# A decoder of five stages: end of the context stage, head of the rotary attention and head of the cross attention reordered

**Profile.** One profiled execution on the slowest core, in us unless ns is written; L12 is line 12 of the kernel. 1 busy time (PEld: TensorE's weight loads), 2 busy tenths in 40 slices (PEclk: granted clock), 3 DMA queues, 4 the chain that ended last, 5 costly groups with the idle time before them and its releaser, 6 DMA issues. The chain is left out here.

```text
span 2353.8 us, 30213 instructions
## 1 busy us (share of the span) xinstructions
PE 2216.7 (94%) x12206; PEld 765.4 (33%) x12206; DVE 949.0 (40%) x1488; ACT 1632.9 (69%) x1298; POOL 477.3 (20%) x254
## 2 busy tenths in 40 slices
PE   7999999899989988999899999999999987999899
PEld 3333333344447732222211111111111113222376
DVE  6766677245441266665211111111211105788111
ACT  4899999733333324555599999999999974566533
POOL 0567777300000034676200000000000000000000
PEclk9899999999999988999899999999999996999999
DMA  1000000055653001000100010010000000000010
GB/s 45 5 10 5 5 1 0 16 188 199 218 188 126 18 24 49 1 1 1 47 1 1 1 44 1 1 44 1 1 1 1 1 1 10 1 1 1 22 36 27
DMA packets 29133, 79.04 MB, mean 34 GB/s; under 512 B 3472, under 2 KB 18976, under 8 KB 26928
## 3 DMA queue, kind: packets, MB, share of 16 engines
q1 hardware_dynamic: 15032, 30.75, 4.3%
q0 software_dynamic: 4384, 29.56, 3.6%
q10 hardware_dynamic: 9592, 16.96, 2.0%
HBM read 71.71 MB, written 5.59 MB: 33 GB/s over the span
## 5 line engine op out<-in xcount | busy, mean ns | idle before, releaser
L1974 ACT ACTIVATE crat_E<-banks 128x1536 f32<-128x1536 f32 x536 | 741.5, 1461 | 23.7 <-PE banks L1863 8.3
L1888 PE MATMUL banks<-crat_E,crat_vst 128*32 128x512 f32 (+1 forms) x3264 | 437.3, 608 | 0.5 <-ACT crat_E L1974 0.4
L1863 PE MATMUL banks<-crat_Q,mid_arena 52*128 52x512 bf16 x1600 | 323.2, 387 | 19.6 <-ACT crat_E L1974 15.3
L2008 DVE COPY crat_vst<-all_crossV 128x96 f32<-128x96 f32 x136 | 34.3, 253 | 636.9 <-PE banks L1888 636.7
L585 POOL TENSOR_TENSOR dist_wsum<-dist_wsum,dist_D 128x1024 f32<-128x1024 f32 x88 | 209.3, 2379 | 7.8
L1590 ACT ACTIVATE rotat_E<-banks 128x1024 f32<-128x1024 f32 x128 | 124.0, 1021 | 116.3 <-PE banks L1474 111.5
L440 DVE TENSOR_SCALAR dist_D<-banks,dist_k 128x512 f32<-128x512 f32 x256 | 178.6, 747 | 59.1 <-PE banks L251 59.1
L1863 PEld LDWEIGHTS banks<-crat_Q,mid_arena 52*128 52x128 bf16 x1600 | 59.5, 94 | 435.8 <-ACT crat_E L1974 302.1
L1656 DVE TENSOR_REDUCE rotat_mx<-banks 128x1 f32<-128x512 f32 x256 | 163.6, 686 | 70.1 <-PE banks L1445 68.7
L1590 ACT ACTIVATE lastat_E<-banks 128x1024 f32<-128x1024 f32 x128 | 123.9, 1020 | 87.1 <-PE banks L1466 87.1
L1656 DVE TENSOR_REDUCE lastat_mx<-banks 128x1 f32<-128x512 f32 x256 | 162.6, 685 | 38.6 <-PE banks L1445 35.9
(11 more groups left out here) (279 smaller groups left out, 2844.7 us busy)
## 6 DMA issues: line engine op xcount, KB each, us to landing
mlp_M<-in_mask POOLq DMA_DIRECT2D x28, 800.5 KB, 5.0
mid_arena<-cross_k SPq DMA_DIRECT2D x42, 204.0 KB
mid_arena<-in_rot_tables ACTq DMA_DIRECT2D x8, 1024.0 KB, 16.3
context_C<-in_ctx SPq DMA_DIRECT2D x17, 384.0 KB, 4.3
cross_k<-mlp_kp ACTq DMA_DIRECT2D x17, 288.0 KB, 2.3
mid_wide<-in_experts SPq DMA_DIRECT2D x8, 512.0 KB, 3.5
last_experts<-in_experts SPq DMA_DIRECT2D x8, 512.0 KB, 3.5
mlp_row<-in_mask POOLq DMA_DIRECT2D x1, 3202.0 KB, 11.3
```

The costliest lines, as they stand in the source:

```text
L1863: last = pe.matmul(PS[:, 3 * (at % 2) + k, :], K[s:s + ROWS, 2 * (g % 2) + pair, c * P:(c + 1) * P], Q[s:s + ROWS, 2 * g + pair, qh * HALF ...
L1888: last = pe.matmul(PS[32 * j:32 * j + 32, 6 + ps % 2, :], vst[keys, (ps * STEPS + c // 3) % 3, c % 3, j, :], E[keys, at // 3 % NE, at % 3, ...
L1974: act.activation(flat(E[:, at % NE, :, :]), flat(PS[:, 3 * (at % 2):3 * (at % 2) + 3, :]), ACT.Exp, scale=CROSS_SCALE).then_inc(s_e, 1)
```

**Timings so far.**

| what | before |
|---|---|
| device time, median of 3 | 2353.14 us (2349.37 to 2361.27) |
| the profiled execution | 2355.47 us, span 2353.8 us |
| TensorE / ScalarE / VectorE busy | 2216.7 (94%) / 1632.9 (69%) / 949.0 us (40%) |
| rotary turn on VectorE, line 1231 | 16, mean 1226 ns |
| rotary maxima on VectorE, line 1656 | 256, mean 686 ns |
| split of the cross head on VectorE, lines 1990, 1992, 1996, 1998 | means 743, 748, 427, 751 ns |
| granted TensorE clock, 800 to 842 us / 847.6 to 854.4 us / 842 to 881 us | 1.00 / 0.66 / 0.81 |

**Reference program.**

```python
x = _layernorm(x + _L0_attn_ref(x, ...), axis=-1)            # distance attention
x = _layernorm(x + _L0_xattn_ref(x, ctx_1024, ctx_1024))     # context stage: gelu(x @ ctx.T) @ ctx, 6404 rows
x = _layernorm(x + _L0_ffn_ref(x, ...), axis=-1)             # routed MLP
x = _layernorm(x + _L1_attn_ref(x, ...), axis=-1)            # rotary attention
x = _layernorm(x + _L1_xattn_ref(ctx_1024, ctx_1024, x, mask_1x1xSxS2_ik1, 16, ...), axis=-1)
x = _layernorm(x + _L1_ffn_ref(x, ...), axis=-1)             # plain attention and routed MLP

def _L1_attn_ref(q, Wq, Wk, Wv, Wo):
    xq, xk, xv = rope(q @ Wq), rope(q @ Wk), q @ Wv          # 16 heads of 64, keys and values doubled
    return softmax(xq @ xk.T * 0.5) @ xv @ Wo

def _L1_xattn_ref(values, keys, query, mask, heads, ...):
    energy = jnp.where(mask == 0, -1e20, (query @ Wq) @ (keys @ Wk).T)   # 16 heads of 8
    return softmax(energy / sqrt(128)) @ (values @ Wv) @ Wo.T + bo
```

**Modification.** In the context stage, the comparison of mask tile i, from the third on, stands ahead of the split of the odd step instead of behind it, and the quarters of the next tile may be loaded three products earlier; the split parts lie in a tile that outlives the stage, and ScalarE waits for their last two stores ahead of the rotary loads instead of at the end of the stage. In the rotary attention three products instead of four stand ahead of the loop, and each of the other five is cut into five pieces (four matmuls of the operand, one of the values), one behind each of the first maxima, where before four were issued whole, one ahead of every eight maxima. In the cross attention, two of the four operations that split the first pairs run on ScalarE.

```diff
 # context stage
-        kp = n.sb("kp", [P, 2, 3, W3], BF16)
+        kp = cross["kp"].rearrange("q (a b c) -> q a b c", b=3, c=W3)
...
-                        pool.wait_ge(s_h, 2 * RING * t + 4 + q)
+                        pool.wait_ge(s_h, 2 * RING * t + 1 + q)
...
                 rest(4, 0)
                 look(1)
-                with dve.Fori(2, NT) as i:
+                rest(5, 1)
+                look(2)
+                rest(6, 0)
+                with dve.Fori(3, NT) as i:
+                    look(i)
                     rest(2 * i + 1, 1)
-                    look(i)
                     rest(2 * i + 2, 0)
...
-                for b in range(2):
-                    act.wait_ge(s_st[b], 16 * ((STEPS + 1 - b) // 2) + 16)
+                cross["stored"] = [16 * ((STEPS + 1 - b) // 2) + 16 for b in range(2)]
 # RotaryTiles.early
+        for b in range(2):
+            eng.wait_ge(self.cross["s_st"][b], self.cross["stored"][b])
 # RotaryOperands
-    AHEAD = 4
+    AHEAD = 3
     STEPS = 2 * GROUPS - AHEAD
+    LOOKS = 8 * GROUPS
+    PIECES = 5
+    def place(self, u):
+        i = max(s for s in range(self.STEPS) if s * self.LOOKS // self.STEPS <= u)
+        return self.AHEAD + i, u - i * self.LOOKS // self.STEPS
+    def piece(self, pe, i, k):
+        PS, pre, o = self.PS, self.pre, self.ORDER[i]
+        if k < 4:
+            eo, h = k // 2, k % 2
+            if i and h == 0:
+                pe.wait_ge(self.s_ta, 2 * i - 1 + eo)
+            last = pe.matmul(PS[:, k, :], pre.W[:, o, eo * P:(eo + 1) * P], half(self.x, h), start=True, stop=True)
+            if h:
+                last.then_inc(self.s_eo, 1)
+            return
         if i >= 2:
             pe.wait_ge(self.s_vals, i - 1)
         pe.matmul(PS[:, 6 + i % 2, :], self.x[:, i * P:(i + 1) * P], pre.wv[:, :], start=True, stop=True
                   ).then_inc(self.s_prod, 1)
+    def tensor(self, pe, u):
+        i, k = self.place(u)
+        if k < self.PIECES:
+            self.piece(pe, i, k)
+    def vector(self, dve, u):
+        i, k = self.place(u)
+        if k in (1, 3):
+            self.turn(dve, i, k // 2)
 # tiled_attention, TensorE and VectorE
-                each = LOOKS // operands.STEPS
-                for i in range(operands.STEPS):
-                    operands.tensor(pe, i)
-                    for at in range(i * each, (i + 1) * each):
-                        look(at)
+                for at in range(LOOKS):
+                    look(at)
+                    operands.tensor(pe, at)
...
-                        if ps == 0 and u % (LOOKS // operands.STEPS) == 0:
-                            operands.vector(dve, u * operands.STEPS // LOOKS)
                         reduce(ps, u)
+                        if ps == 0:
+                            operands.vector(dve, u)
 # cross_main, ScalarE
-                for h in range(2):
-                    act.wait_ge(s_qn, h + 1)
-                    act.activation(half(qa, h), PS[:, 6 + h, :], ACT.Abs).then_inc(s_qa, 1)
+                act.wait_ge(s_qn, 1)
+                act.activation(half(qa, 0), PS[:, 6, :], ACT.Abs).then_inc(s_qa, 1)
+                for p in range(2):
+                    act.wait_ge(s_piece, p + 1)
+                    act.activation(p0[:, p, :], PS[:, 4 + p, :], ACT.Identity, bias=tiles.rows[:, 0:1]).then_inc(s_part, 1)
+                for p in range(2):
+                    act.wait_ge(s_left, p + 1)
+                    act.activation(p1[:, p, :], rest[:, p, :], ACT.Copy).then_inc(s_part, 1)
+                act.wait_ge(s_qn, 2)
+                act.activation(half(qa, 1), PS[:, 7, :], ACT.Abs).then_inc(s_qa, 1)
 # cross_main, VectorE
-                    split(4 + p, p, p, 0)
+                    dve.wait_ge(s_part, p + 1)
+                    dve.scalar_tensor_tensor(rest[:, p, :], p0[:, p, :], tiles.rows[:, 1:2], PS[:, 4 + p, :], ALU.mult, ALU.add
+                                             ).then_inc(s_left, 1)
+                for p in range(2):
+                    dve.wait_ge(s_part, p + 3)
+                    dve.wait_ge(s_left, p + 1)
+                    dve.scalar_tensor_tensor(half(Q[:, p, :], 0), p1[:, p, :], tiles.rows[:, 2:3], rest[:, p, :], ALU.mult,
+                                             ALU.add).then_inc(s_q, 1)
```

More of the change, by code:

```diff
@@ L757, in context_mlp @@
         s_rest = n.sem("rest")
-        s_st = [n.sem("st0"), n.sem("st1")]
+        s_st = cross["s_st"]
         def steps(eng, body):
@@ L1166, with __init__ @@
 class RotaryTiles:
-    def __init__(self, nc, ctx, a, arena, wo2):
+    def __init__(self, nc, ctx, a, arena, wo2, cross):
         n = Names(nc, ctx, "rotpre")
-        self.a = a
+        self.a, self.cross = a, cross
         self.W = arena.take([2 * GROUPS, 2 * P])
@@ L1208, in scratch @@
         self.A = E[:, 0:2, :, :].rearrange("q i (e h) t -> q i e (h t)", h=2)
-    def product(self, pe, i):
+    def place(self, u):
+        i = max(s for s in range(self.STEPS) if s * self.LOOKS // self.STEPS <= u)
+        return self.AHEAD + i, u - i * self.LOOKS // self.STEPS
+    def piece(self, pe, i, k):
         PS, pre, o = self.PS, self.pre, self.ORDER[i]
[L1212 to L1215, removed]
+        if k < 4:
+            eo, h = k // 2, k % 2
+            if i and h == 0:
                 pe.wait_ge(self.s_ta, 2 * i - 1 + eo)
-            for h in range(2):
-                last = pe.matmul(PS[:, 2 * eo + h, :], pre.W[:, o, eo * P:(eo + 1) * P], half(self.x, h),
-                                 start=True, stop=True)
-            last.then_inc(self.s_eo, 1)
+            last = pe.matmul(PS[:, k, :], pre.W[:, o, eo * P:(eo + 1) * P], half(self.x, h), start=True, stop=True)
+            if h:
+                last.then_inc(self.s_eo, 1)
+            return
         if i >= 2:
@@ L1224, in product, with turn @@
                   ).then_inc(self.s_prod, 1)
[L1226 to L1232, removed]
+    def turn(self, dve, i, eo):
+        dve.wait_ge(self.s_eo, 2 * i + eo + 1)
+        if i >= 2:
+            dve.wait_ge(self.s_sum, i - 1)
+        dve.tensor_tensor(self.A[:, i % 2, eo, :], self.PS[:, 2 * eo:2 * eo + 2, :].rearrange("q a b -> q (a b)"),
+                          self.pre.C[:, self.ORDER[i], eo, :], ALU.mult).then_inc(self.s_ta, 1)
     def tensor_first(self, pe):
+        pe.wait_ge(self.pre.s_in, self.pre.LOADED)
         for i in range(self.AHEAD):
-            self.product(pe, i)
+            for k in range(self.PIECES):
+                self.piece(pe, i, k)
         pe.wait_ge(self.s_cast, 2)
-    def tensor(self, pe, i):
-        self.product(pe, self.AHEAD + i)
+    def tensor(self, pe, u):
+        i, k = self.place(u)
+        if k < self.PIECES:
+            self.piece(pe, i, k)
     def tensor_done(self, pe):
@@ L1248, in vector_first @@
         for i in range(self.AHEAD):
-            self.turn(dve, i)
-    def vector(self, dve, i):
-        self.turn(dve, self.AHEAD + i)
+            for eo in range(2):
+                self.turn(dve, i, eo)
+    def vector(self, dve, u):
+        i, k = self.place(u)
+        if k in (1, 3):
+            self.turn(dve, i, k // 2)
     def scalar(self, act):
@@ L1278 @@
 class PlainOperands:
-    STEPS = 1
     def __init__(self, nc, ctx, PS, x, weights, Q, K, Qb, Kb, vst, wproj, sel, rows):
@@ L1818, in cross_main @@
         s_xp, s_xc, s_o, s_on, s_y, s_dve, s_rl = (n.sem(k) for k in ("xp", "xc", "o", "on", "y", "dve", "rl"))
+        s_part, s_left = n.sem("part"), n.sem("left")
         def flat(t):
@@ L2342, in decoder @@
                  "kaux": nc.dram_tensor("cross_kaux", (4, KPAD), BF16).ap()}
[L2343 to L2346, removed]
+        cross["s_st"] = [n.sem("st0"), n.sem("st1")]
         with ExitStack() as mid:
@@ L2350, in decoder @@
             wo = m.sb("wo", [P, HALF])
+            cross["kp"] = wide[:, 2:4, :].rearrange("q a t -> q (a t)").bitcast(BF16)[:, 0:2 * 3 * 3 * P]
+            with ExitStack() as early:
+                context = ContextTiles(nc, early, a)
+                layer_norm(nc, PS, "ln1", center, onesd, x, x, Y=6, bias=cols[:, 0:1], early=context)
+                context_mlp(nc, PS, x, a, 6, cross, context)
             experts = ExpertTiles(m, wide[:, 0:2, :], wo[:, 0:320], a["small0"], a["experts0"])
@@ L2360, in decoder @@
                 V = r.sb("V", [P, NT, HALF])
-                pre = RotaryTiles(nc, inner, a, Arena(arena), V[:, NT - 2:NT, :])
+                pre = RotaryTiles(nc, inner, a, Arena(arena), V[:, NT - 2:NT, :], cross)
                 routed_mlp(nc, PS, "moe0", x, ident, experts, ACT.Relu, True, early=pre)
```

**Forecast.** TensorE was taken to bound most of the kernel, with the change acting at three seams where it waits: context +1, rotary head -9, cross head -1.6, about -9.5 us, giving 2343.5 us, range 2336 to 2352.

**Outcome.** New time over old: 0.9967, so close to no change.

The changed kernel took 2347.05 us (median, 2338.74 to 2353.01) against 2353.69 us of the kernel before in the same comparison (2349.25 to 2361.27). The ratio is 0.9967, 95% interval 0.9957 to 0.9977, so 5.4 to 10.1 us were saved, 7.8 at the ratio itself. The profiled execution took 2348.52 us, its span is 2346.9 us.

What follows compares the result with a forecast made beforehand.

Steps and rivals of the forecast that it cites:

- The late comparison costs what the shorter end gives: Context stage: the shorter end gives some 5 us, the late third comparison delays a product some 6 us; together +1 us.
- a lower clock behind the wait: Context stage: after the product that slips some 6 us, a lower clock adds about 1 us.
- VectorE needs 6.5 us for each product, with waits 7.5, which is 9 us less: Rotary head: 6.4 reduces (4.0 us) and two 1.23 us turns per product; five end at 872 instead of 881.24.
- half the clock through the first maxima: Rotary head, strongest way to slower: pieces take double, five steps 11 us each, head ends at 889; 2361 us.
- About 1.6 us go in the cross head: Cross head: ScalarE does two of four split operations, so about 1.6 us of TensorE's 3.95 us wait go.

**Why the prediction was right, and where its steps missed.**

The forecast was 2343.5 us (2336 to 2352), with a change within half a per cent as the likeliest case. Measured were 2347.05 us, ratio 0.9967: the direction, the range and the likeliest case hold, and 9.5 us forecast stand against 7.8 by the ratio (5.4 to 10.1).

**The main cause.** Most of the gain is made in the head of the rotary attention. From its first product to the reduce of its first maxima it took 60.09 us before (58.99 and 60.12 in two other traces with the old head) and takes 52.22 now. With the rotary edits alone the kernel took 2348.3 us against 2353.36, ratio 0.998 (0.997 to 0.999), and the stretch was 52.22 us as well. More than half of these 7.9 us is TensorE's clock. Before, eight looks (small bf16 matmuls of scores, 0.38 us each, with 0.21 us of idle time between them) stood in front of each block of a product, the granted clock over the head was 0.80, and the blocks took 5.96, 5.40 and 5.17 us instead of 3.60. With a piece behind nearly every look the granted clock over the head is 1.00. A run that left the blocks where they were and put one useless bf16 matmul behind each look also had a granted clock of 1.00, the blocks at 3.60 us and the stretch at 55.49: 4.6 us less without moving any product, 5.7 in the blocks less about 1.1 that the useless matmuls cost. The remaining 3.3 us of the stretch are put down to products that run while VectorE reduces; no run took this part by itself.

**"The late comparison costs what the shorter end gives": held.** The forecast: the mask comparison, moved ahead of a split, comes late because its mask does, a product of TensorE slips some 6 us, and the context stage takes 1 us more. The wait is 7.05 us (5.20 with the context edits alone); from the first mask load to the first rotary product it is 346.68 us, before 346.38. The 1 us that the forecast added for a lower clock behind the wait does not show: TensorE's busy time from the first mask load to the next layer norm is 197.45 us, before 197.37. With the context edits alone the ratio is 0.9995 (0.9983 to 1.0006). That the mask's arrival makes the wait, and not the new order, is shown by a run that loaded only a quarter of each later mask tile and a few columns more: no wait of TensorE for a split, and a stage shorter by 13.4 us than with the context edits and the whole load.

**"VectorE needs 6.5 us for each product, with waits 7.5, which is 9 us less": the number of a step right by luck, the engine wrong, and too much in sum.** A step (one product among six looks) takes 7.47 us. But VectorE is busy 32.59 of 39.40 us and TensorE 37.08: five pieces at 1.37 us each with their looks, and a sixth look of 0.6, set the step on TensorE. The five steps of 7.5 us reach only to the last look. The third step holds a seventh look (8.08 us), and from the last look to the reduce of the maxima another 1.2 us pass; both were left out. So the maxima come 7.9 us sooner, not 9.

**The clock was only named as the way to lose.** The forecast feared half the clock through the first maxima and a time of 2361 us. The traces showed the reverse: the pieces kept the clock up, and it was the old order that let it fall. The forecast set steps at full clock against a measured end (881.24 us) that held the lower one, so the clock's part of the gain stood in its 9 us unseen. That its sum came near is in part luck. The Trainium skill, "TensorE: Matmul & The Clock Gate", section "A second HAM failure mode: psum-queue depth-cycling", tells of a matmul loop through PSUM banks whose short idle times between groups of matmuls make the clock swing between its two levels. This case's trace agrees: with idle gaps of 0.21 us between looks through two banks the clock over the head was 0.80, and 1.00 once the gaps were filled.

**A term that was not in the sum.** Of the 7.9 us only 5.8 reach the first exponential (65.35 to 59.55 us after the first product). The last of the eight casts on ScalarE now starts at 879.64, behind the reduce of the maxima (879.02), where before it started 2.6 us ahead of it, and ScalarE goes on to issue loads and to load its table before it can start the exponential. ScalarE's timeline in the changed kernel:

```profile
879.64 1.06 ACT L1278 ACTIVATE rot_Kb<-rot_K 128x1024 bf16<-128x1024 f32 x1 [1.71 <-POOL rot_K L1288]
...
880.49 4.53 ACTq L1741 DMA_DIRECT2D mid_arena<-cross_k  x6
885.05 1.28 ACT L1577 ACT_TABLE_LOAD   x1 [4.35 <-issue]
886.35 1.94 ACT L1603 ACTIVATE rotat_E<-banks 128x1024 f32<-128x1024 f32 x2
```

The first scores were ready at 884.62 (the last of their matmuls starts at 883.97 and takes 0.65), the exponential began at 886.35. With the table load put ahead of the issues the first exponential came 1.28 us sooner, but the kernel was not measurably faster: ratio 0.9967 again (0.995 to 0.9985). The Trainium skill, "ScalarE: Activation LUTs", section "What ACT_TABLE_LOAD costs", gives about 1283 ns for such a load; the trace agrees with 1.28 us. Behind the first exponential the stage is another 1.3 us shorter (265.64 us to the first product of the cross attention, before 266.90), which no run takes apart; so its whole gain is 7.1 us.

**"About 1.6 us go in the cross head": held.** From the first product of the cross attention to its first scores it was 9.33 us and is 7.70. The forecast gave the number without its working, and this edit was not run by itself; the 1.6 us are read from the traces.

What stays open: how much of the 4.6 us that the clock gives in the head reaches the end of the stage when the blocks are kept. With the useless bf16 matmul behind each look 3.2 us were left there, and the ratio, 0.9984 (0.9965 to 1.0003), does not separate it from nothing.

**What to carry to other kernels.**

Before products are moved between small matmuls, read the granted clock of the stretch and compare a block that follows the small ones with the same block elsewhere: here it was 5.96 against 3.60 us, and over three blocks 5.7 us that no wait showed. A piece that filled the gap paid twice here, by its overlap and by the clock. A piece of work taken off the end of a stage and put ahead of another consumer pays only if its own data are there; the time of a load, 11 to 12 us here, has to be counted from the moment its buffer comes free.

**What the hardware showed that was not expected.**

- A useless f32 matmul of 192 columns behind a bf16 look makes the pair take 0.84 us, a bf16 matmul of 512 columns 0.64; the look alone, paced by VectorE's reduce, takes 0.60. The f32 one with fewer columns was the dearer one.
- Cutting a product up has a price. Inside a block five f32 matmuls of 512 columns follow each other in 4.29 us (825.54 to 829.83 before), 0.86 each; as a piece between two bf16 looks one takes 1.06 us (850.41 to 851.47 after).
- The lower clock may come back later. With a useless matmul behind each look (bf16, then f32) the 7 us before the first exponential had a granted clock of 0.91 and 0.93 instead of 0.51, but the 30 us behind it 0.74 and 0.73 instead of 0.83. With the pieces of products in their place it did not: 0.66, then 0.85.
- The start of the program, the same in all kernels, took between 473.59 and 480.56 us up to the context stage; in the first 100 us the granted clock was 0.88 in the trace before and 0.83 in the one after. A stage's gain of a few us is read from its own stretch, not from two spans.
